# A two-layer transformer on one Trainium2 chip: softmax attention run from the last tile down with one expert's unit inside it, statistics on ScalarE at the first network's end, and weight pieces, head order and residual loads changed

## The chip, the cores and the metric

The kernel runs on the 8 cores of one Trainium2 chip. Every core does the same work on a batch element of its own, and the cores exchange nothing. The time is that of the slowest core, in microseconds (us) on the device. A core has five engines that this text names: TensorE (PE; its weight loads are PEld), VectorE (DVE), ScalarE (ACT), GpSimd (POOL) and SyncE (SP). GpSimd and SyncE issue most of the DMA transfers.

## What is computed

One batch element is a matrix x of 2048 rows (tokens) and 1024 columns. Four parts follow each other, each with a residual add:

```python
x = x + layernorm(L0_attn(layernorm(x)))   # softmax attention, causal, values mixed over 3 neighbours
x = x + layernorm(L0_ffn(layernorm(x)))    # 1024 -> 4096 -> 1024, Gelu, weights rounded to -1, 0, 1
x = x + layernorm(L1_attn(layernorm(x)))   # linear attention with a decay
x = x + layernorm(L1_ffn(layernorm(x)))    # the two parts below

# L1_ffn, first part: one softmax attention, its q, k, v and output mixed over 8 experts by rw
n1 = LN(x); rw = gating(n1)
q, k, v = (einsum('btc,ech,bte->bth', n1, w, rw) for w in (q_proj, k_proj, v_proj))
attn = softmax(causal(q @ k.T * scale)) @ v
hs = x + einsum('bth,ehc,bte->btc', attn, o_proj, rw)
# second part: 8 dense experts of 1024 -> 1024 -> 1024, mixed by rw2
n2 = LN(hs); rw2 = gating(n2)
inter = gelu(einsum('btc,eci->btei', n2, w1))
out = hs + einsum('btei,eic,bte->btc', inter, w2, rw2)
```

## The kernel before

Each engine has its own program, a list of instructions in fixed order that wait for each other by semaphores. So an instruction that waits holds up everything behind it on its engine. Tokens are handled in 16 tiles of 128 rows. Matmuls are in bf16, mostly 128 x 128 weights against 512 columns, eight of them (over 1024 inputs) to one result.

**V stage** (about 0 to 108 us). TensorE computes v in four token groups of eight column groups, fc = 0 to 7, eight matmuls each (`v_group`, L433; a row of the trace may join two groups). For the tiles of the next token group ScalarE applies the layer norm (`n_apply`, out n0t, L1517) after the evicts of fc 0, 2, 4, 6, and TensorE transposes the result after fc 1, 3, 5, 7 (`n_transposes`, L423); VectorE copies it to n_fm.

**First attention** (220 to 391 us), `for it in range(NT + 1)`. Per tile: scores (ps_s), row maximum on VectorE (smx), Exp on ScalarE (P), transposes on TensorE (ps_at), evict on ScalarE (PT, L1580), product with the values (ps_o, L587), then VectorE's o_sb (L1196), statistics, the residual add into xin, statistics again. ScalarE also adds up the absolute values of the first network's weights, 64 tiles `wabs` of 128 x 1024 (`abs_sum`, L1511): `abs_tiles(it)` says which of them come at the end of iteration it, three in iterations 0 and 1 and two after that. The residual rows xin are loaded ahead of the loop, all four buffers at once.

**First network** (391 to 910 us), 32 steps n (8 chunks of 512 hidden units by 4 token groups). In each, `ffn_inner` (L665, Gelu on ScalarE as hf) and `ffn_outer` (L695); VectorE adds ps_y into X (L1276). The last chunk is n = 28 to 31, and there each finished tile gets its layer norm and residual: `y_stats` (VectorE, L1053 and L1234), the root on GpSimd, `x2_make` (VectorE, L1240, with the residual rows xr loaded back), and `n3_stats` for the four tiles that the next block begins with. ScalarE evicts the set-up products of the next block in between (`l1_setup_evict`, L1624 to 1628).

**Second attention block** (910 to 1207 us): linear attention tile by tile from the last tile down, and behind it the projections of the expert attention (`proj_unit`, L720, 8 experts a tile, 128 units k in all). Their weights wqkv are loaded by GpSimd (`moa_weights(e)`, three DMAs for each expert e), 0 to 4 at the first network's end and 5 to 7 behind it.

**Softmax attention of the experts** (1207 to 1401 us), `for it in range(NT + 5)`, one software pipeline in which TensorE does, for different tiles: scores of tile it (L975), transposes of P of tile it-1 (`pt_block`, L926), `o_proj` of tile it-3 (L938, 16 matmuls in two halves), gate values of tile it-5 (L843), transposes of asc of tile it-2 (L999), the product with v of tile it-1 (L1008), transposes of the normalised rows tmh of tile it-4 into ps_n2m (L1016). ScalarE's order in an iteration is: evict PT (L1749), tmh (L1756), Exp (L1762), afm (L1769), evict q_fm (L1774, eight pieces; semaphore s_e7), and in every fourth iteration, once four tiles have gate values, the gating's Exp (L1710). Tile it has 128 (it+1) columns of scores, so tiles get wider. `op_b`, the 8 output projections, is loaded by one DMA of 2048 KB after the last projection unit. In the last four iterations, it = 17 to 20, the first unit of the experts' network is begun (`moe_inner_part`).

**Experts' network** (1401 to 2303 us), 32 units n (expert n // 4, token group n % 4): `moe_inner(n)` (L954, four parts of two halves, Gelu on ScalarE as hm, L1742) and `moe_outer(n)` (L1033, four tiles of two halves); VectorE adds ps_m times the gate into X2 (L1494).

## Time and profile before

| | |
|---|---|
| median of 3 runs | 2301.88 us (2301.31 to 2302.03) |
| profiled execution, its own time | 2304.73 us |
| its span on the slowest core (core 7) | 2303.2 us |
| spans of the 8 cores | 2286.8 to 2303.2 us |
| mean granted TensorE clock | 0.963 to 0.968 of full speed |
| TensorE busy | 2076.8 us, 90% |
| VectorE, ScalarE, GpSimd busy | 1116.7, 769.3, 325.1 us |

The trace is of core 7. Busy time is time in which an engine executes; register, branch and semaphore instructions and the issue of DMAs are not counted as busy. A timeline row begins with the start and the duration in us, then engine, line, operation, output<-inputs, shapes and how many instructions are joined (x16), and in brackets how long the engine was idle before it and on what it waited.
### The profile page before, as it was taken

The numbers are of one execution on the slowest core, as the hardware profiler recorded it, in microseconds if no ns is written. First come the engines' busy times: TensorE is split into PE (matmuls) and PEld (weight loads), VectorE is DVE, ScalarE is ACT, GpSimd is POOL, SyncE is SP. The second block draws the span as 40 slices with busy tenths as digits, with TensorE's granted clock in tenths as the row PEclk, the third lists the DMA queues.
The fourth block names the chain that finished last, engine by engine and source line by source line (L and its number), as shares of the span: only waits on it lengthen the run. The fifth ranks groups of instructions, "written<-read, shape, count | busy, mean of one in ns | idle before, by whom it ended". The sixth has DMA issues, their size and how long they took to land.

```text
span 2303.2 us, 34431 instructions; the slowest of 8 cores (2286.8 to 2303.2 us)
## 1 busy us (share of the span) xinstructions
PE 2076.8 (90%) x11906; PEld 1045.8 (45%) x11906; DVE 1116.7 (48%) x1887; ACT 769.3 (33%) x1146; POOL 325.1 (14%) x729
## 2 busy tenths in 40 slices
PE   5997798999999985699986679999999999999996
PEld 2544354444444432366653444444444444444442
DVE  4465766666666657677755652222222222222255
ACT  3466664433333321455515663111111111111122
POOL 3200433100000034434310110000000000000033
PEclk9999899999999997699998989999999999999998
DMA  9447954522222284400007004222222222221134
GB/s 214 62 136 212 281 177 139 119 73 74 74 74 74 65 92 99 75 38 38 32 16 110 1 2 73 37 38 37 37 37 37 37 37 37 37 43 31 37 112 144
DMA packets 91324, 177.95 MB, mean 77 GB/s; under 512 B 31596, under 2 KB 36756, under 8 KB 91156
## 3 DMA queue, kind: packets, MB, share of 16 engines
q0 software_dynamic: 57200, 66.67, 16.8%
q1 hardware_dynamic: 33956, 109.08, 15.3%
q8 instruction: 101, 1.65, 0.3%
q14 instruction: 67, 0.55, 0.1%
HBM read 199.88 MB, written 25.17 MB: 98 GB/s over the span
## 4 chain that ended last, share of the span: by engine, by line
PE 78%; DVE 6%; issue 5%; DMA 4%; ACT 4%; POOL 2%; DVEq 0%; POOLq 0%; ACTq 0%; SPq 0%
PE ps_m L1033 18%; PE ps_h L665 9%; PE ps_i5a L954 9%; PE ps_i5b L954 9%; PE ps_y L695 9%; PE ps_pj L720 6%; PE ps_o L587 2%; PE ps_s L561 2%; PE ps_om L938 2%; PE ps_qkv L433 2%; PE ps_qkv L481 2%; DMA wv_b<-L_attn_W_qkv 1%; DVE bst L1053 1%; PE ps_w L624 1%; PE ps_qkv L463 1%
## 5 line engine op out<-in xcount | busy, mean ns | idle before, releaser
L1494 DVE SCALAR_TENSOR_TENSOR X<-ps_m,rw_tm,X 128x512 f32<-128x512 f32 x256 | 190.9, 750 | 651.0 <-PE ps_m L1033 651.0
L1033 PE MATMUL ps_m<-w2b,hm 128*128 128x512 bf16 x2048 | 447.6, 379 | 1.9 <-DVE X L1494 1.9
L1033 PEld LDWEIGHTS ps_m<-w2b,hm 128*128 128x128 bf16 x2048 | 200.1, 98 | 244.3 <-issue 3.3
L695 PE MATMUL ps_y<-w2c,hf 128*128 128x512 bf16 x1024 | 232.7, 385 | 25.2 <-DVE X L1276 25.2
L1742 ACT ACTIVATE hm<-ps_i5a 128x1024 bf16<-128x1024 f32 x64 | 65.6, 1025 | 536.0 <-PE ps_i5a L954 536.0
L954 PE MATMUL ps_i5a<-q_fm,w1b 128*128 128x512 bf16 x1024 | 237.6, 386 | 7.6 <-ACT hm L1742 7.6
L665 PE MATMUL ps_h<-q_fm,w1c 128*128 128x512 bf16 x1024 | 238.3, 385 | 1.4 <-ACT w1c L1614 1.4
L954 PE MATMUL ps_i5b<-q_fm,w1b 128*128 128x512 bf16 x1024 | 231.4, 379 | 1.7 <-ACT hm L1742 1.7
L1276 DVE TENSOR_TENSOR X<-X,ps_y 128x512 f32<-128x512 f32 x224 | 152.5, 687 | 127.5 <-PE ps_y L695 127.3
L1636 ACT ACTIVATE hf<-ps_h,b_pp 128x512 bf16<-128x512 f32 x128 | 88.2, 689 | 327.6 <-PE ps_h L665 327.5
L720 PE MATMUL ps_pj<-wqkv,n1b 128*128 128x384 bf16 x1024 | 183.7, 328 | 9.1 <-DVE v_tm L1304 5.8
L695 PEld LDWEIGHTS ps_y<-w2c,hf 128*128 128x128 bf16 x1024 | 99.1, 99 | 145.0 <-issue 35.3
L954 PEld LDWEIGHTS ps_i5a<-q_fm,w1b 128*128 128x128 bf16 x1024 | 101.5, 99 | 133.1 <-issue 16.6
L954 PEld LDWEIGHTS ps_i5b<-q_fm,w1b 128*128 128x128 bf16 x1024 | 100.1, 98 | 122.2 <-issue 2.2
L665 PEld LDWEIGHTS ps_h<-q_fm,w1c 128*128 128x128 bf16 x1024 | 100.0, 99 | 117.0 <-issue 8.6
L720 PEld LDWEIGHTS ps_pj<-wqkv,n1b 128*128 128x128 bf16 x1024 | 95.8, 98 | 65.2 <-issue 13.0
L1742 ACT ACTIVATE hm<-ps_i5b 128x1024 bf16<-128x1024 f32 x64 | 65.6, 1026 | 146.7 <-PE ps_i5b L954 146.7
L1189 DVE SCALAR_TENSOR_TENSOR wtb<-tw,taus,thr 128x1024 bf16<-128x1024 f32 x64 | 82.2, 1284 | 11.3 <-DVE thr L1186 11.1
L1053 DVE BATCH_NORM_STATS2 bst<-X 128x6 f32<-128x512 f32 x128 | 81.9, 681 | 3.9 <-DVE X L1276 1.7
L1299 DVE SCALAR_TENSOR_TENSOR acc<-ps_pj,rw_tm,acc 128x384 f32<-128x384 f32 x96 | 59.2, 616 | 41.1 <-PE ps_pj L720 40.6
L587 PE MATMUL ps_o<-C_tm,PT 128*128 128x512 bf16 x272 | 65.0, 395 | 13.9 <-ACT PT L1580 13.7
L938 PE MATMUL ps_om<-op_b,afm 128*128 128x512 bf16 x256 | 64.9, 401 | 13.3 <-DMA op_b<-L_ffn_o_proj 9.5
(321 smaller groups left out, 2399.7 us busy)
## 6 DMA issues: line engine op xcount, KB each, us to landing
wabs<-L_ffn_W SPq DMA_DIRECT2D x64, 512.0 KB, 5.4
tw<-L_ffn_W SPq DMA_DIRECT2D x64, 512.0 KB, 3.9
w1b<-L_ffn_w POOLq DMA_DIRECT2D x8, 2048.0 KB, 15.4
w2b<-L_ffn_w POOLq DMA_DIRECT2D x8, 2048.0 KB, 15.2
xs<-L_attn_x SPq DMA_DIRECT2D x8, 1024.0 KB, 11.9
xin<-L_attn_x POOLq DMA_DIRECT2D x16, 512.0 KB, 7.1
x_sc<-xin POOLq DMA_DIRECT2D x16, 512.0 KB, 6.3
xr<-x_sc SPq DMA_DIRECT2D x16, 512.0 KB, 4.6
```

The costliest lines, as they stand in the source:

```text
L587: ins = t.matmul(ps_o[:, half * 512:(half + 1) * 512], PT1[:, j * 128:(j + 1) * 128], C_tm[:, j * D + half * 512:j * D + (half + 1) * 512] ...
L665: ins = t.matmul(ps_h[ic][:], w1c[c % 2][:, dc * 512 + ic * 128:dc * 512 + (ic + 1) * 128], act_fm[:, dc * T + g_ * 512:dc * T + (g_ + 1) ...
L695: ins = t.matmul(ps_y[k % 3][:], hf[n % 2][:, ic * 512 + u * 128:ic * 512 + (u + 1) * 128], w2c[c % 2][:, ic * 1024 + half * 512:ic * 1024 ...
L720: ins = t.matmul(ps_pj[k % 2][:, 0:384], n1b[p // 4 % 2][:, cc * 512 + (p % 4) * 128:cc * 512 + (p % 4 + 1) * 128], wqkv[:, e * 3072 + cc ...
L938: ins = t.matmul(ps_om[:, half * 512:(half + 1) * 512], afm[i % 2][:, e * 128:(e + 1) * 128], op_b[:, e * 1024 + half * 512:e * 1024 + (ha ...
L954: ins = t.matmul(ps_i5[ipr % 2][:, half * 512:(half + 1) * 512], w1b[:, o + cc * 1024 + ic * 128:o + cc * 1024 + (ic + 1) * 128], act_fm[: ...
L1033: ins = t.matmul(ps_m5[k % 4][:], hm[n % 2][:, ic * 512 + u * 128:ic * 512 + (u + 1) * 128], w2b[:, o + ic * 1024 + half * 512:o + ic * 10 ...
L1053: ins = v.bn_stats(bst[:, 12 * u + 6 * half:12 * u + 6 * half + 6], src[:, half * 512:(half + 1) * 512])
L1276: v.tensor_add(dd, dd, ps_y[k % 3][:]).then_inc(s_yadd, 1)
L1494: v.scalar_tensor_tensor(dd, ps_m5[k % 4][:], rw2_tm[:, i * 8 + e:i * 8 + e + 1], dd, ALU.mult, ALU.add).then_inc(s_mev, 1)
L1636: s.activation(hf[n % 2][:, ic * 512:(ic + 1) * 512], ps_h[ic][:], AF.Gelu, bias=b1_pp[:, c * 4 + ic:c * 4 + ic + 1]).then_inc(s_hev, 1)
L1742: s.activation(hm[n % 2][:, ipr * 1024:(ipr + 1) * 1024], ps_i5[ipr % 2][:], AF.Gelu).then_inc(s_mg, 1)
```

## The change

It has five parts. (1) In the V stage n_apply comes at fc 0, 1, 3, 4 and the transposes at fc 2, 3, 5, 6. (2) In the first attention abs_tiles gives 2 tiles in iteration 0, none in 1, 2 in 2, 3 in each of 3 to 6, then 2. The loads of xin 0 and 1 are issued as soon as part of the projections is done, 2 and 3 a little later. (3) At the first network's end the statistics of the first 12 finished tiles move from VectorE to ScalarE (`y_sum`, Identity with a row sum; `y_square`, Square with a row sum; GpSimd turns them into mean and root), x2_make moves to n = 29 to 31, n3_stats to n = 30 and 31, and the loads of wqkv are split: expert 0 first, 1, 2, 3 one ahead of each group of four roots, 4 and 5 in iteration 0 of the next block, 6 and 7 in iterations 1 and 2. (4) The last projection tile takes its experts in the order 2, 3, 4, 5, 0, 1, 6, 7, so that op_b, which lies where some of wqkv was, is loaded in four pieces after units 121 to 124; the first o_proj waits for all four. (5) The softmax attention goes from tile 15 down to tile 0, so tiles get narrower. Unit 0 of the experts' network (expert 0, now token group 3) is put into its iterations: one inner part in each of it = 8 to 11 and two outer halves in each of 12 to 15, with VectorE's adds. The last four iterations now hold inner parts of unit 1, and the loop behind begins at unit 2. hm has three buffers.

The core of the diff:

```diff
     def abs_tiles(it):
-        a = NQ + 2 * it + min(it, 2)
-        return range(a, min(64, a + (3 if it < 2 else 2)))
+        if it < 2:
+            return range(NQ, NQ + 2) if it == 0 else range(0)
+        a = NQ + 2 * it - 2 + min(max(it - 3, 0), 4)
+        return range(a, min(64, a + (3 if 3 <= it < 7 else 2)))
+    def moe_group(n):
+        return 3 - n if n < 4 else n % 4
+    def inner_psum(n, ipr):
+        return ps_i5[1 if n == 0 else ipr % 2]
+    def outer_psum(k):
+        return ps_mf[k % 2] if k < 8 else ps_m5[k % 4]
+    def expert(k):
+        return (2, 3, 4, 5, 0, 1, 6, 7)[k % 8] if k >= 120 else k % 8
...
-                if tg < 3 and fc % 2 == 1:
-                    n_transposes(4 * tg + 4 + fc // 2)
+                if tg < 3 and fc in (2, 3, 5, 6):
+                    n_transposes(4 * tg + 4 + (2, 3, 5, 6).index(fc))
...
         def moe_inner_part(n, ipr):
...
+            if n == 0:
+                if ipr == 0:
+                    t.wait_ge(s_e7, 4)
+                    t.wait_ge(s_ex, 8)
+                else:
+                    t.wait_ge(s_mg, k)
...
         for it in range(NT + 5):
             if it < NT:
-                i = it
+                i = 15 - it
...
+            if 8 <= it < 12:
+                moe_inner_part(0, it - 8)
+            elif 12 <= it < 16:
+                moe_outer_unit(2 * (it - 12))
+            j = it - 1
+            if 0 <= j < NT:
+                pt_block(j, 0)
...
-        for n in range(1, 32):
+        for n in range(2, 32):
             moe_inner(n)
-            moe_outer(n - 1)
-        moe_outer(31)
+            for x in range(8):
+                moe_outer_unit(8 * (n - 1) + x)
...
# VectorE, first network, step n, tile u
-                x = 4 * (n - 28) + u
-                if 28 <= n < 31:
-                    v.wait_ge(s_yadd, 8 * n + 2 * u + 2)
-                    y_stats(x)
-                    if x > 0:
-                        x2_make(x - 1)
-                elif n == 31:
-                    n3_stats(u)
+                if n >= 29:
+                    x2_make(4 * (n - 29) + u)
+                if n == 30 and u >= 2:
+                    v.wait_ge(s_x2y, 4)
+                    n3_stats(u - 2)
+                if n == 31 and u < 2:
+                    n3_stats(u + 2)
...
# ScalarE, end of step n of the first network, and of an iteration of the attention
+            if n >= 29:
+                x = 4 * (n - 29)
+                y_sum(x)
+                y_sum(x + 1)
+                y_square(x)
...
-            if 0 <= i < NT and i % 4 == 3:
-                gate_exp(1, i - 3)
+            j = it - 5
+            if 0 <= j < NT and j % 4 == 3:
+                gate_exp(1, 15 - j)
+            if 8 <= it < 12:
+                moe_gelu(0, it - 8)
             if it > NT:
-                moe_gelu(0, it - NT - 1)
+                moe_gelu(1, it - NT - 1)
...
# GpSimd
+        g.wait_ge(s_qp, 48)
+        xin_load(0)
+        xin_load(1)
         g.wait_ge(s_qp, 80)
-        g.wait_ge(s_abs, NQ)
-        for i in range(4):
-            xin_load(i)
+        g.wait_ge(s_ct, 48)
+        xin_load(2)
+        xin_load(3)
...
-        for e in range(5):
-            moa_weights(e)
-        for x in range(12):
+        moa_weights(0)
+        for x in range(0, 12, 4):
+            moa_weights(1 + x // 4)
+            y_mean(x)
...
+        for x, (e0, e1) in enumerate(((0, 1), (1, 4), (4, 7), (7, 8))):
+            g.wait_ge(s_pj, 121 + x)
+            g.dma_start(out=op_b[:, e0 * 1024:e1 * 1024].rearrange("p (e c) -> p e c", c=1024),
```

Where instructions stand. On TensorE, one iteration of the softmax attention before (scores of tile 10, which has 11 blocks):

```order
L975 MATMUL ps_S<-qk_fm 128x512 x2
L975 MATMUL ps_S<-qk_fm 128x384
L977 MATMUL ps_S<-mneg,idbf 128x128
L926 MATMUL ps_T<-idbf,P_155 128x128 x8
L938 MATMUL ps_om<-op_b,afm_160 128x512 x8
L926 MATMUL ps_T<-idbf,P_155 128x128 x2
L938 MATMUL ps_om<-op_b,afm_160 128x512 x8
L843 MATMUL ps_ag<-q_fm 128x128 x8
L845 MATMUL ps_ag<-sim_b,q_fm 128x8 x8
L999 MATMUL ps_T<-idbf,asc_157 128x128 x8
L1008 MATMUL ps_ag<-v_tm,PT_156 128x128 x10
L1016 MATMUL ps_n2m<-idbf,tmh_161 128x128 x8
```

And iteration 9 now (scores of tile 6):

```order
L1039 MATMUL ps_S<-qk_fm 128x512
L1039 MATMUL ps_S<-qk_fm 128x384
L1041 MATMUL ps_S<-mneg,idbf 128x128
L980 MATMUL ps_i5b<-q_fm,w1b 128x512 x8
L958 MATMUL ps_T<-idbf,P_154 128x128 x8
L970 MATMUL ps_om<-op_b,afm_159 128x512 x16
L980 MATMUL ps_i5b<-q_fm,w1b 128x512 x8
L875 MATMUL ps_ag<-q_fm 128x128 x8
L877 MATMUL ps_ag<-sim_b,q_fm 128x8 x8
L1071 MATMUL ps_T<-idbf,asc_158 128x128 x8
L1080 MATMUL ps_ag<-v_tm,PT_156 128x128 x8
L1088 MATMUL ps_n2m<-idbf,tmh_162 128x128 x8
```

Two inner halves (ps_i5b) have come in, one ahead of the transposes of P and one ahead of the gate values, and the tile has fewer blocks. On ScalarE, the same loop before:

```order
L1774 ACTIVATE q_fm<-ps_n2m,lnw_pp 128x128 x8
L1749 ACTIVATE PT_156<-ps_T 128x896
L1756 ACTIVATE tmh_162<-X_92,nmH,rsH 128x1024
L1762 ACTIVATE P_155,rsum<-ps_S,smx 128x1024
L1769 ACTIVATE afm_160<-ps_T 128x1024
L1774 ACTIVATE q_fm<-ps_n2m,lnw_pp 128x128 x8
```

And now:

```order
L1860 ACTIVATE q_fm<-ps_n2m,lnw_pp 128x128 x8
L1825 ACTIVATE hm_166<-ps_i5b 128x1024
L1833 ACTIVATE PT_156<-ps_T 128x896
L1840 ACTIVATE tmh_161<-X_92,nmH,rsH 128x1024
L1847 ACTIVATE P_154,rsum<-ps_S,smx 128x768
L1854 ACTIVATE afm_159<-ps_T 128x1024
L1860 ACTIVATE q_fm<-ps_n2m,lnw_pp 128x128 x8
```

The Gelu (hm) stands behind the evict of q_fm and ahead of the next evict of PT. On ScalarE at the end of the first network, from the evict of Amat (set-up) on, before:

```order
L1626 ACTIVATE Amat<-ps_wf 128x256
L1636 ACTIVATE hf_97<-ps_h,b_pp 128x512
L1626 ACTIVATE BTm<-ps_wf 128x256
```

And now:

```order
L1687 ACTIVATE Amat<-ps_wf 128x256
L1695 ACTIVATE tmc_119,ysum<-X_92 128x1024 x2
L1700 ACTIVATE tmc_119,ysq<-X_92,nY 128x1024
L1695 ACTIVATE tmc_119,ysum<-X_92 128x1024
L1700 ACTIVATE tmc_119,ysq<-X_92,nY 128x1024
L1695 ACTIVATE tmc_119,ysum<-X_92 128x1024
L1700 ACTIVATE tmc_119,ysq<-X_92,nY 128x1024 x2
L1709 ACTIVATE hf_97<-ps_h,b_pp 128x512
L1687 ACTIVATE BTm<-ps_wf 128x256
```

Eight passes over 128 x 1024 stand between one step's last evict and the next step's first Gelu (hf).

## Rows read from the trace of the kernel before

**Rows 1.** The page: busy time by engine; the chain that ended last, by engine

```profile
PE 2076.8 (90%) x11906; PEld 1045.8 (45%) x11906; DVE 1116.7 (48%) x1887; ACT 769.3 (33%) x1146; POOL 325.1 (14%) x729
...
PE 78%; DVE 6%; issue 5%; DMA 4%; ACT 4%; POOL 2%; DVEq 0%; POOLq 0%; ACTq 0%; SPq 0%
```

**Rows 2.** Windows: us; busy PE, PEld, DVE, ACT, POOL; granted clock; DMA; GB/s

```profile
219.70:266.00 46.30, 25.90 (x144) 13.26 (x145) 27.97 (x48) 29.25 (x55) 17.23 (x36) 0.82 0.94 281
832.00:915.70 83.70, 53.78 (x215) 21.46 (x212) 59.57 (x95) 10.59 (x17) 33.88 (x55) 0.85 0.69 116
940.00:960.00 20.00, 11.99 (x76) 7.76 (x76) 9.75 (x20) 8.93 (x18) 9.56 (x24) 0.50 0.07 27
1206.80:1237.50 30.70, 15.55 (x97) 8.07 (x97) 12.41 (x24) 8.25 (x18) 3.13 (x6) 0.72 0.97 148
1237.50:1271.10 33.60, 26.12 (x257) 16.13 (x258) 22.42 (x45) 28.22 (x53) 4.05 (x12) 1.00 0.32 54
1271.10:1362.50 91.40, 64.02 (x620) 40.72 (x618) 59.82 (x132) 60.72 (x104) 10.55 (x28) 0.93 0.01 1
1401.00:2303.00 902.00, 874.45 (x4033) 394.75 (x4031) 236.47 (x336) 148.88 (x144) 48.90 (x110) 0.99 0.24 52
```

**Rows 3.** Waits of PE, 39.95 to 92.7: us in total, times, longest

```profile
PE ps_tr L423 <- ACT n0t L1517: 3.7, 8, 0.6
PE ps_qkv L433 <- DVE n_fm L1069: 2.7, 3, 1.1
```

**Rows 4.** ScalarE's wait for weight loads; VectorE's timeline at tiles 0 and 3

```profile
ACT wabs L1511 <- DMA wabs<-L_ffn_W: 12.9, 6, 2.7
...
231.34 1.28 DVE L1196 SCALAR_TENSOR_TENSOR o_sb<-D_tm,npii,ps_o 128x1024 f32<-128x1024 bf16 x1 [6.57 <-PE ps_o L587]
...
257.97 1.25 DVE L1196 SCALAR_TENSOR_TENSOR o_sb<-D_tm,npii,ps_o 128x1024 f32<-128x1024 bf16 x1
```

**Rows 5.** End of the first network: waits, and one add, statistics, wide Identity

```profile
PE ps_y L695 <- DVE X L1276: 25.2, 10, 8.6
...
DVE X L1240 <- DMA xr<-x_sc: 13.0, 2, 6.8
...
896.77 1.28 DVE L1276 TENSOR_TENSOR X<-X,ps_y 128x512 f32<-128x512 f32 x2
898.22 1.29 DVE L1053 BATCH_NORM_STATS2 bst<-X 128x6 f32<-128x512 f32 x2 [0.17 <-DVE X L1276]
...
935.54 1.15 ACT L1688 ACTIVATE tmd<-X,nmX 128x1024 bf16<-128x1024 f32 x1 [1.03 <-DVE X L1377]
```

**Rows 6.** GpSimd's first issue of a weight load; TensorE in the second block

```profile
911.56 0.96 POOL L1893 DMA_DIRECT2D wqkv<-L_ffn_q_proj  x1 [0.89 <-issue]
...
936.20 0.22 PE L811 MATMUL ps_sa<-STm,p_tm 128*128 128x128 bf16 x1 [2.40 <-POOL qd L1949]
```

**Rows 7.** TensorE's timeline in the softmax attention

```profile
1224.62 5.12 PE L938 MATMUL ps_om<-op_b,afm 128*128 128x512 bf16 x16 [9.51 <-DMA op_b<-L_ffn_o_proj]
...
1280.26 0.27 PE L926 MATMUL ps_T<-idbf,P 128*128 128x128 bf16 x1 [6.18 <-ACT PT L1749]
1280.38 3.57 PE L938 MATMUL ps_om<-op_b,afm 128*128 128x512 bf16 x8
...
1305.04 0.77 PE L1008 MATMUL ps_ag<-v_tm,PT 128*128 128x128 bf16 x11 [1.10 <-DVE glst L1317]
```

**Rows 8.** ScalarE's timeline in the loop and behind it

```profile
1278.95 0.23 ACT L1710 ACTIVATE t8a<-lgall 128x32 f32<-128x32 f32 x1 [4.63 <-DVE lgall L1334]
...
1296.81 2.92 ACT L1774 ACTIVATE q_fm<-ps_n2m,lnw_pp 128x128 bf16<-128x128 bf16 x8 [1.19 <-PE ps_n2m L1016]
...
1403.91 1.28 ACT L1742 ACT_TABLE_LOAD   x1
1405.21 1.03 ACT L1742 ACTIVATE hm<-ps_i5b 128x1024 bf16<-128x1024 f32 x1
```

**Rows 9.** The chain that ended last: one outer unit group

```profile
1416.90 13.81 PE ps_m L1033 x64
```

More of the change, by code:

```diff
@@ L275, in build @@
     with ExitStack() as z:
-        ps_i5 = [ps(z, "ps_i5%s" % nm, [128, 1024], F32) for nm in "ab"]
+        ps_i5 = [ps(z, "ps_i5a", [128, 1024], F32)]
+        with ExitStack() as y:
+            ps_mf = [ps(y, "ps_mf%d" % k, [128, 512], F32) for k in range(2)]
+        ps_i5.append(ps(z, "ps_i5b", [128, 1024], F32))
         ps_m5 = [ps(z, "ps_m5%d" % k, [128, 512], F32) for k in range(4)]
@@ L962, in moe_inner, with moe_outer_unit @@
                 moe_inner_part(n, ipr)
+                moe_inner_half(n, ipr, 1)
+        def moe_outer_unit(k):
+            n, u, half = k // 8, k % 8 // 2, k % 2
+            o = (n // 4 % 2) * 8192
+            if k % 8 == 0:
+                if n % 4 == 0:
+                    t.wait_ge(s_mw2[n // 4 % 2], 16 * (n // 8 + 1))
+                t.wait_ge(s_mg, 4 * (n + 1))
+            if 2 <= k < 8:
+                t.wait_ge(s_mev, k - 1)
+            elif k >= 8:
+                t.wait_ge(s_mev, k - 3)
+            for ic in range(ND):
+                ins = t.matmul(outer_psum(k)[:], hm(n)[:, ic * 512 + u * 128:ic * 512 + (u + 1) * 128],
+                               w2b[:, o + ic * 1024 + half * 512:o + ic * 1024 + (half + 1) * 512],
+                               start=(ic == 0), stop=(ic == ND - 1))
+            ins.then_inc(s_mm, 1)
         t.wait_ge(s_qke, 16)
@@ L1010, in tensor_program @@
+            if 0 <= j < NT:
+                t.wait_ge(s_pte, cmoa[j + 1])
+                t.wait_ge(s_asc, j)
+                if j >= 4:
+                    t.wait_ge(s_nge, 16 + j - 3)
+                for b in range(16 - j):
+                    ins = t.matmul(ps_ag[:, 0:128], PT2[:, b * 128:(b + 1) * 128], v_tm[:, b * 128:(b + 1) * 128],
+                                   start=(b == 0), stop=(b == 15 - j))
                 ins.then_inc(s_pv, 1)
-            i = it - 4
-            if 0 <= i < NT:
-                t.wait_ge(s_ap7, i + 1)
+            j = it - 4
@@ L1436, in vector_program, with moe_add @@
         v.wait_ge(s_x3st, 256)
+        def moe_add(k):
+            n, u, half = k // 8, k % 8 // 2, k % 2
+            i = moe_group(n) * 4 + u
+            dd = X2[:, i * D + half * 512:i * D + (half + 1) * 512]
+            v.wait_ge(s_mm, k + 1)
+            if n >= 4:
+                before = 8 * (7 - n) + k % 8 if n < 8 else k - 32
+                v.wait_ge(s_mev, before + 1)
+            v.scalar_tensor_tensor(dd, outer_psum(k)[:], rw2_tm[:, i * 8 + n // 4:i * 8 + n // 4 + 1], dd,
+                                   ALU.mult, ALU.add).then_inc(s_mev, 1)
         for it in range(NT + 6):
```

370 lines of the change are left out of this document (197 added, 173 removed).

## The prediction

> **What bounds the kernel now.** I read the page first. The engine line has TensorE busy for 2076.8 of 2303.2 us, and the chain that ended last is TensorE for 78% of the span, with VectorE, DMA, ScalarE, GpSimd and issue behind it [rows 1]. So a gain has to be either TensorE work that goes away (this change removes none) or time in which TensorE waits. The windows, cut at the borders of the stages, show where those waits are [rows 2]. The last 902 us, the expert network, leave TensorE 27.5 us idle. The end of the first network (832 to 915.7) leaves 29.9 us idle, the start of the first attention (219.7 to 266) 20.4, and the fill of the softmax attention (1206.8 to 1237.5) 15.2. The attention loop from 1271.1 to 1362.5 leaves 27.4 of 91.4. The five edits touch exactly these places, so I price them one by one and add.
>
> **V stage (the apply and transposes of the next tiles at other column groups).** In 39.9 to 92.7 TensorE waits 3.7 us in 8 pieces for n0t from ScalarE and 2.7 us in 3 pieces for n_fm from VectorE [rows 3]. The pieces fall where the transposes of a tile come one column group (eight matmuls, 1.73) after its apply. After, two groups, 3.45, lie between each apply and its transposes, and the last tile's transposes come a group earlier, which gives VectorE that much more for n_fm. The waits are 0.4 to 1.1 each and the added cover is 1.73, so all 6.4 us go, if ScalarE, which now has two applies in a row, holds its order; **-6.4**, bounds -4 and -7.
>
> **First attention (absolute sums moved, residual loads earlier).** ScalarE waits 12.9 us in 6 pieces for the wabs loads [rows 4]. Those sums sit ahead of the first two evicts of PT in ScalarE's fixed order, so VectorE's first o_sb starts at 231.34 after 6.57 idle, and at 257.97 it has caught up with itself (no wait in the row). After, iteration 1 has no sum and the first evict is due when its transposes are. VectorE's own chain per tile is about 7.6 us where it is not waiting, so its o_sb of the tile that now starts at 257.97 would start near 251.0: 3.3, 4.8, 6.8 and 7.0 us are won at tiles 0 to 3. VectorE keeps the lead because from there on it is TensorE, with ever longer products, that sets the pace. The third sum in iterations 3 to 6 costs 1.25 of ScalarE each, in iterations where ScalarE waits for more than that later. **-7**, bounds -4 and -8. It needs the DMA engines, which are 94% busy in this window, to deliver xin as early as it is now asked for. If they don't, nothing is won (-0).
>
> **End of the first network (statistics on ScalarE, weight pieces).** TensorE waits 25.2 us in 10 pieces for VectorE's X adds, and VectorE itself waits 13.0 us in two pieces for xr, while 15 weight loads queued at once are under way [rows 5]. Twelve pairs of statistics (1.29 a pair, and 0.21) leave VectorE, 18 us, and the weight loads are spread in threes. ScalarE takes two passes over a tile for each statistic: a row of that shape is 1.15 and its read-out 0.2, so a group of four tiles is 8 x 1.25 = 10 us, and in its fixed order this block lies ahead of four Gelus and of the set-up evict that TensorE waits for. I work out a new stall of 3.95 us in n=30 and 4.9 in n=31, about 3 us at half clock after them. From 875.7 on VectorE is the limit: 16 adds at 0.60, 8 residual products at 1.20 (back to back), 4 statistics at 1.47 are 25.1, and 3 for waits on xr and the rstd, with the last pieces of n3t behind them: 906.4 instead of 915.6. **-9**, bounds 0 and -13.
>
> **Start of the second attention block.** Three weight loads each (0.89 us apiece on GpSimd's queue, 2.6 in all) now stand in iterations 1 and 2, where TensorE already waits 2.40 for GpSimd's qd [rows 6]. One of them comes through nearly whole: **+2.5**, bounds 0 and +4.
>
> **Softmax attention from the last tile down, and MoE unit 0 in it.** Two parts.
>
> *Fill.* TensorE's o_proj waited 9.51 us for op_b, whose 2048 KB came as one load late [rows 7]; now it comes in four pieces, each after a projection group, so this wait goes. But the first five iterations now are the widest. A wide iteration of the loop is 10.1 us, 2.8 of it the q_fm evict that the fill has not yet: 5 x 7.3 = 36.5 against the 30.7 of [rows 2], **+5.8** with the op_b wait already gone.
>
> *The loop from iteration 5.* Before, iterations 5 to 8 take 33.6 us and 9 to 16 take 91.4 [rows 2]; two of the latter are gating iterations of about 16.4, since TensorE's transposes wait 6.18 there for ScalarE's evict, which stands behind the gating Exp [rows 7, 8]. After: iterations 5 to 7 are wide, 10.4, 9.55, 9.45. In iteration 8 the first inner half waits for the q_fm evict (3.0 after the end of n2m): 3.0 + 10.1 + 0.4 = 13.5. Iterations 10 to 12: the next inner part has one PSUM buffer, so it waits for the Gelu of the part before, which in ScalarE's order comes after that iteration's q_fm evict: 2.92, table load 1.28, Gelu 1.03 [rows 8], so TensorE stands still until 5.4 after the end of n2m. Then follow 16 inner matmuls 3.45, transposes 0.45, o_proj 3.45, gates 0.65, afm's transposes 0.45, a wait of 0.7 (1.10 in the wide rows [rows 7]), PV 0.5, n2m 0.45: 10.1. The idle stretch costs clock: eight matmuls took 3.57 after 6.18 idle, and sixteen took 5.12 after 9.51 idle where 3.45 is the full-clock price (16 of the 64 in 13.81 [rows 9]). I charge 1.6: 17.1 each. In iteration 9 the Gelu stands behind the gating Exp, which came 7.85 after the end of n2m (1278.95 against 1271.1): 10.4 + 10.2 + 2.3 = 22.9. Iteration 13 is a gating iteration with two outer units in its idle part, 14.2; 14 and 15 are 10.1 each (3.45 of outer units on a narrow tile, no Gelu); 16 is 7.8. The sum is 159.3 against 125.0: **+34.3**. Eight more table loads are in it, of which half lie on TensorE's path.
>
> *What comes back.* The tail stays (its inner part is now unit 1). Behind the loop, 61 blocks of 13.81 stand instead of 63 [rows 9]: **-27.6**. Net of the part: 5.8 + 34.3 - 27.6 = **+12.5**, bounds 0 and +20 short of the rival below. So the interleave, as ordered here, pays for 27.6 us of matmul work with 34.3 us, since the time it fills is not the time TensorE idled in.
>
> **Sum:** -6.4 - 7 - 9 + 2.5 + 12.5 = -7.4. The profiled execution took 2304.73 us (span 2303.2), so 2297.3 for it; it lies 2.85 above the median of the runs, 2301.88, from which I take the same 7.4: **2294.5**. The bounds of the five terms, added as squares, are 12 above and 13 below; I take three quarters of that for this case alone, 2284 to 2304.
>
> **A rule that speaks against the interleave.** A table load is 1.28 us here, for each change between Exp and Gelu [rows 8]. The Trainium skill ("ScalarE: Activation LUTs", section "Rules for kernel authors") says to do all calls of one table set before switching to the next and to budget about 2.7 us for a switch; this change alternates the sets eight more times. By the page's figure the four switches on TensorE's path would cost 1.4 us more each, an estimate, and the sum would be -1.8; the trace has 1.28 for each, so I keep -7.4.
>
> **The rivals.**
> *The interleave is covered* (0.12). If the Gelu is done long before TensorE asks for it, iterations 9 to 12 lose their waits of 4.3 and 3 x 6.4: 23.5 us less, 2271. For it: ScalarE is idle a third of the loop (60.72 of 91.4 busy [rows 2]). Against it: the order is fixed, and the q_fm evict stands ahead of the Gelu.
> *The end of the network wins nothing* (0.10). The set-up evicts behind ScalarE's 10 us blocks stall TensorE as long as VectorE did; the xr loads still come late. 0 for -9: 2303.5, no change.
> *The DMA engines don't follow in the first attention* (0.04): 2301.5, no change. For it: 94% busy, 281 GB/s.
> *A switch of function costs more than its load* (0.03). ScalarE would need to drain ahead of each load; by the rows the gap between load and Gelu is 0.02. To cost as much as a second load, 1.28 on each of four, it makes 2299.6. The skill's rule above is the reason to ask.
> *Slower: TensorE stays at the low clock in the Gelu iterations* (0.21). After a stall of 5 us in each of them TensorE is busy for 10 of 17 us, 60%. From 940 to 960 it was busy 60% too, and the granted clock was 0.50 throughout [rows 2]. Then each of iterations 9 to 12 has 9.3 us of matmul work at 1.2 GHz instead of 2.4: 37.2 more, less the 7.1 that I charged already: +30, 2324.6. Against it: 1271.1 to 1362.5 had 0.93 with TensorE 70% busy. The kernel is slower than before by more than 0.2% once the loop's net cost passes 24.5, that is once each of the five inner iterations takes 2.4 more than I have.
>
> **How the numbers follow.** The forecast has 0.50. It is only 2.8 us past the bound of 0.2% (4.6 us, about what a measurement of this kernel can tell from no change), so of the 0.50 I give 0.38 to faster, 0.11 to the same and 0.01 to slower. Faster: 0.38 + 0.12 = 0.50. Same: 0.11 + 0.10 + 0.04 + 0.03 = 0.28. Slower: 0.01 + 0.21 = 0.22. The range reaches from 2270, the covered case, to 2314, a third of the way into the low-clock case; about 0.15 lies above and 0.04 below. Since cases of both signs hold most of the chance, the forecast's own range, 2284 to 2304, stands beside it.
>
> **What would show each step.** V stage: no waits on n0t over 0.1 in 40 to 90. First attention: o_sb of tile 3 near 244 instead of 257.97 less the earlier start of the stage. Network's end: TensorE waits on ScalarE's set-up evicts of 4 to 5 us in n=30 and 31, no xr load over 7 us, n3t about 9 us earlier on the stage's own clock. Loop: TensorE's inner matmuls waiting for hm of ScalarE, 4.6 us in three iterations and 9.6 in one, each after a table load; n2m of iteration 16 at 196 after the loop's start (before 155.7). Wrong would make it: no wait on hm there; clock 0.5 in all of it; or waits on xin in the first attention.

## The result and the profile after

The changed kernel takes 2307.52 us, the median of 10 runs, against 2301.97 us for the kernel before: a ratio of 1.0024, 95% interval 1.0014 to 1.0034. It is slower by 0.24%, where 0.3% faster was forecast. The time lies in the range, on the other side of before.
The page of the profile after (core 3, span 2309.1 us), the busy line and the chain that ended last:

```profile
PE 2085.4 (90%) x11906; PEld 1052.0 (46%) x11906; DVE 1099.4 (48%) x1851; ACT 806.5 (35%) x1202; POOL 323.4 (14%) x744
...
PE 79%; DVE 6%; issue 6%; ACT 4%; POOL 3%; DMA 2%; DVEq 0%; POOLq 0%; ACTq 0%; SPq 0%
```

Against [rows 1], VectorE has 17 us less and ScalarE 37 us more; TensorE is busy 9 us longer for the same 11906 matmuls (one weight load for each), at a mean granted clock of 0.956 against 0.964. The balance stays hidden in these lines. It shows when the span is cut at TensorE's first or last row of each stage, on all eight cores. The table has medians over the cores of one profiled execution each, in us. "Fill" runs from the first scores of the softmax attention to the end of the first n2m, "loop" from there to the last n2m. By core a stage varies too: the V stage by 79.7 to 83.3 us before and 71.1 to 76.8 after, the first network by 502.9 to 511.2 and 497.0 to 500.8.

| | V stage | 1st attention | 1st network | 2nd block | fill | loop | experts |
|---|---|---|---|---|---|---|---|
| before | 81.6 | 172.9 | 509.2 | 292.5 | 28.6 | 154.6 | 894.3 |
| after | 73.9 | 165.4 | 498.7 | 301.2 | 35.2 | 192.7 | 867.1 |
| difference | -7.7 | -7.5 | -10.5 | +8.7 | +6.6 | +38.1 | -27.2 |

With 0.8 us less ahead of the V stage and 0.2 less in the rest it sums to -0.5. In these two executions the middle of the eight spans goes from 2299.9 to 2299.5 us, and the slowest, which is the metric, from 2303.2 to 2309.1. Over nine executions of the changed kernel the slowest core lies 7.4 us above the middle one on average. How much of this is the change is not settled. The kernel before, run beside the experiments on four chips, has 3.3, 4.0, 6.7 and 10.3. On the chip with 4.0, the changed kernel with 40 short instructions added (below) has 5.2, and its middle core is 1.0 us slower than that of the kernel before. One part can be placed: the second block took 291.9 to 292.6 us on the eight cores before, and takes 299.2 to 305.2 now.

The windows of core 7, the core of [rows 2], in the stretches that answer to those (us; busy PE, PEld, DVE, ACT, POOL; granted clock; DMA share; GB/s): start of the first attention, end of the first network, fill, iteration 9, iterations 10 to 12, experts.

```profile
208.30:254.70 46.40, 32.77 (x201) 17.60 (x202) 36.11 (x61) 34.96 (x63) 20.56 (x45) 0.89 0.92 289
800.00:886.80 86.80, 66.94 (x295) 28.32 (x293) 47.57 (x67) 43.91 (x72) 33.41 (x70) 0.90 0.65 106
1188.30:1222.50 34.20, 24.17 (x205) 15.84 (x206) 21.78 (x26) 16.81 (x18) 1.10 (x4) 0.80 0.90 138
1265.10:1287.90 22.80, 12.34 (x85) 6.64 (x83) 8.63 (x30) 11.00 (x17) 2.27 (x5) 0.78 0.00 1
1287.90:1339.50 51.60, 34.23 (x238) 17.92 (x236) 17.59 (x35) 31.02 (x48) 3.01 (x9) 0.80 0.00 1
1430.00:2297.30 867.30, 841.37 (x3880) 379.96 (x3878) 228.27 (x312) 139.78 (x135) 46.92 (x108) 0.99 0.25 53
```

In a stretch of the first attention as long as that in [rows 2] TensorE is now busy 32.8 us instead of 25.9, and at the end of the network 77% instead of 64%. In iterations 10 to 12 it is busy 34.2 of 51.6 us.

**Where the gains are seen.** VectorE's o_sb of tiles 0 and 3 on core 7, and the waits of TensorE for the set-up evicts and for ps_y at the network's end (core 7, page columns as in [rows 5]):

```profile
215.10 1.28 DVE L1254 SCALAR_TENSOR_TENSOR o_sb<-D_tm,npii,ps_o 128x1024 f32<-128x1024 bf16 x1 [1.33 <-PE ps_o L619]
...
237.72 1.25 DVE L1254 SCALAR_TENSOR_TENSOR o_sb<-D_tm,npii,ps_o 128x1024 f32<-128x1024 bf16 x1
```

```profile
PE ps_y L727 <- DVE X L1329: 8.2, 8, 2.4
...
PE ps_wf L676 <- ACT BTm L1687: 3.8, 1, 3.8
...
PE ps_wf L681 <- ACT Zb L1689: 3.6, 1, 3.6
```

Tile 3 follows tile 0 after 22.6 us, where [rows 4] have 26.6; 6.57 us of idle ahead of tile 0 are 1.33. The 25.2 us of waits for VectorE of [rows 5] are 8.2, and two waits for ScalarE of 3.8 and 3.6 us are new.

**Where it is lost: the start of the second block.** GpSimd's timeline on core 7. It stands still for 9.74 us ahead of the first load of expert 5 (7.6 to 13.2 us on the eight cores), and the profile shows nothing that released it:

```profile
881.93 0.90 POOL L1983 DMA_DIRECT2D wqkv<-L_ffn_v_proj  x1
892.58 0.88 POOL L1983 DMA_DIRECT2D wqkv<-L_ffn_q_proj  x1 [9.74 <-issue]
893.44 0.89 POOL L1983 DMA_DIRECT2D wqkv<-L_ffn_k_proj  x1
```

and TensorE waits for pd, which stands behind it in GpSimd's order; first that row, then the sum of such waits in the stretch:

```profile
897.22 0.59 PE L812 MATMUL ps_dh<-p_tm,pd 128*128 128x256 bf16 x2 [6.25 <-POOL pd L2037]
```

```profile
PE ps_dh L812 <- POOL pd L2037: 13.7, 3, 6.2
```

**Where it is lost: the Gelu iterations.** TensorE's second inner part to first outer unit on core 7, one row for each wait for hm:

```profile
1254.81 1.89 PE L980 MATMUL ps_i5b<-q_fm,w1b 128*128 128x512 bf16 x8 [2.76 <-ACT q_fm L1860]
...
1275.48 3.57 PE L980 MATMUL ps_i5b<-q_fm,w1b 128*128 128x512 bf16 x8 [9.92 <-ACT hm L1825]
...
1293.43 3.57 PE L980 MATMUL ps_i5b<-q_fm,w1b 128*128 128x512 bf16 x8 [5.10 <-ACT hm L1825]
...
1311.12 3.42 PE L980 MATMUL ps_i5b<-q_fm,w1b 128*128 128x512 bf16 x8 [5.43 <-ACT hm L1825]
...
1328.11 3.46 PE L1023 MATMUL ps_mf<-w2b,hm 128*128 128x512 bf16 x8 [5.21 <-ACT hm L1825]
```

ScalarE's timeline on core 7 through one of these waits shows what stands ahead of the Gelu, and the two table loads of an iteration:

```profile
1288.04 2.90 ACT L1860 ACTIVATE q_fm<-ps_n2m,lnw_pp 128x128 bf16<-128x128 bf16 x8 [0.52 <-PE ps_n2m L1088]
1290.96 1.28 ACT L1825 ACT_TABLE_LOAD   x1
1292.26 1.02 ACT L1825 ACTIVATE hm<-ps_i5b 128x1024 bf16<-128x1024 f32 x1
1297.69 0.92 ACT L1833 ACTIVATE PT<-ps_T 128x896 bf16<-128x896 bf16 x1 [4.41 <-PE ps_T L958]
...
1299.76 1.28 ACT L1847 ACT_TABLE_LOAD   x1
```

### The profile page after: what moved, and what is told of

The parts are those of the page before. It is cut to its first block, busy times and chain, and to the rows that moved or that the text cites. A ratio compares the mean times of both kernels' runs of the same rounds, so it can differ in the third digit from the quotient of the medians.

```text
span 2309.1 us, 34504 instructions; the slowest of 8 cores (2292.1 to 2309.1 us)
## 1 busy us (share of the span) xinstructions
PE 2085.4 (90%) x11906; PEld 1052.0 (46%) x11906; DVE 1099.4 (48%) x1851; ACT 806.5 (35%) x1202; POOL 323.4 (14%) x744
## 4 chain that ended last, share of the span: by engine, by line
PE 79%; DVE 6%; issue 6%; ACT 4%; POOL 3%; DMA 2%; DVEq 0%; POOLq 0%; ACTq 0%; SPq 0%
PE ps_m L1023 17%; PE ps_i5b L980 10%; PE ps_h L697 10%; PE ps_i5a L980 9%; PE ps_y L727 9%; PE ps_pj L752 6%; PE ps_o L619 3%; PE ps_qkv L465 2%; PE ps_s L593 2%; PE ps_om L970 2%; DMA wv_b<-L_attn_W_qkv 2%; DVE bst L1111 1%; PE ps_qkv L513 1%; PE ps_w L656 1%; PE ps_qkv L495 1%
## 5 line engine op out<-in xcount | busy, mean ns | idle before, releaser
L1497 DVE SCALAR_TENSOR_TENSOR X<-ps_m,rw_tm,X 128x512 f32<-128x512 f32 x248 | 185.1, 750 | 629.2 <-PE ps_m L1023 629.2
L1023 PE MATMUL ps_m<-w2b,hm 128*128 128x512 bf16 x1984 | 433.5, 379 | 1.9 <-DVE X L1497 1.9
L1023 PEld LDWEIGHTS ps_m<-w2b,hm 128*128 128x128 bf16 x1984 | 193.6, 98 | 236.9 <-issue 3.2
L980 PE MATMUL ps_i5b<-q_fm,w1b 128*128 128x512 bf16 x1056 | 245.7, 386 | 24.9 <-ACT hm L1825 22.2
L980 PE MATMUL ps_i5a<-q_fm,w1b 128*128 128x512 bf16 x992 | 230.5, 387 | 7.8 <-ACT hm L1825 7.8
L980 PEld LDWEIGHTS ps_i5a<-q_fm,w1b 128*128 128x128 bf16 x992 | 98.6, 100 | 129.5 <-issue 17.1
L1825 ACT ACTIVATE hm<-ps_i5b 128x1024 bf16<-128x1024 f32 x66 | 67.6, 1024 | 142.0 <-PE ps_i5b L980 142.0
L465 PE MATMUL ps_qkv<-n_fm,wv_b 128*128 128x512 bf16 x256 | 63.0, 397 | 10.8 <-DMA wv_b<-L_attn_W_qkv 10.8
L1572 ACT ACTIVATE wabs<-wabs 128x1024 f32<-128x1024 f32 x64 | 67.0, 1050 | 5.4 <-DMA wabs<-L_ffn_W 5.4
```

The source lines that it names most:

```text
L465: ins = t.matmul(ps_qkv[k % 3][:], wv_b[:, kc * 1024 + fc * 128:kc * 1024 + (fc + 1) * 128], n1_fm[:, kc * T + tg * 512:kc * T + (tg + 1) ...
L980: ins = t.matmul(inner_psum(n, ipr)[:, half * 512:(half + 1) * 512], w1b[:, o + cc * 1024 + ic * 128:o + cc * 1024 + (ic + 1) * 128], act_ ...
L1023: ins = t.matmul(outer_psum(k)[:], hm(n)[:, ic * 512 + u * 128:ic * 512 + (u + 1) * 128], w2b[:, o + ic * 1024 + half * 512:o + ic * 1024 ...
L1497: v.scalar_tensor_tensor(dd, outer_psum(k)[:], rw2_tm[:, i * 8 + n // 4:i * 8 + n // 4 + 1], dd, ALU.mult, ALU.add).then_inc(s_mev, 1)
L1825: s.activation(hm(n)[:, ipr * 1024:(ipr + 1) * 1024], inner_psum(n, ipr)[:], AF.Gelu).then_inc(s_mg, 1)
```

## The experiments

All ratios are to the kernel before, run on the same chip in the same job. Stage lengths are read as in the table above.

### The fifth edit undone

Attention upward, no unit in it, the rest as changed.

```diff
-                i = 15 - it
+                i = it
...
-            if 8 <= it < 12:
-                moe_inner_part(0, it - 8)
-            elif 12 <= it < 16:
-                moe_outer_unit(2 * (it - 12))
```

> The kernel before with everything of the change but its fifth part: attention goes upward again, unit 0 of the experts stays behind it; V stage, first attention, network's end with weight pieces, head order and op_b in four pieces as changed. Theory 1 (each part acts as the stage lengths of the two profiles say, and the interleave is a net loss): V stage 9 shorter, first attention 7.5 shorter, network's end 10.5 shorter, second block 8.7 longer, and the 9.5 us wait for op_b gone in the fill for at least 7 of them: about 2276. Rival (the losses sit in the spread of the cores and the weight pieces, the interleave itself costs nothing): no better than 2300.

Measured 0.9916 (0.9887 to 0.9945), 2282.92 us, 7 above the 2276 that was expected; the middle core lies at 2275.0 on average, so here too the sum of stages fits the middle core and not the slowest. Fill 20.0, loop 154.5, experts 893.6, second block 301.0. So the first four edits are worth 0.8%, with the second block's loss still in them, and the fifth costs 1.1% (1.0024 against 0.9916, from two jobs): +15.2 in the fill, +38.2 in the loop, -26.5 behind it. The fill also shows what op_b in pieces is worth: 28.6 becomes 20.0.

### Downward, without the unit

```diff
-            if 8 <= it < 12:
-                moe_inner_part(0, it - 8)
-            elif 12 <= it < 16:
-                moe_outer_unit(2 * (it - 12))
...
-        for n in range(2, 32):
+        for n in range(1, 32):
             moe_inner(n)
```

> The changed kernel without unit 0 of the experts in the attention: tiles still go from the last down, unit 0 is in the last four iterations and the loop behind begins at unit 1, as before. It parts the fifth edit in two. Theory 1 (both halves cost: downward order moves the wide tiles into the fill, the interleave pays 38 us for 27): against the run without the fifth part (fill 20.0, then 154.5) the fill is 15 longer and the rest about 6 shorter, 1.004 of that kernel, near 0.9955 of before; MoE back at 893.6. Rival (the fill is long since inner parts or their loads come early): fill back at 20, time at 0.992 of before.

Measured 0.9944 (0.992 to 0.9969), 2294.23 us. Fill 34.2, loop 147.6, experts 894.7. The order alone costs 14.2 in the fill and gives back 6.9 in the loop; the unit inside costs 192.7 - 147.6 = 45.1 in the loop and 1.0 in the fill for 27.6 behind it. Both halves cost.

### The Gelu ahead of the evict

```diff
                 s.activation(afm[j % 2][:], ps_T[:], AF.Identity).then_inc(s_ate, 1)
+            if 8 <= it < 12:
+                moe_gelu(0, it - 8)
...
-            if 8 <= it < 12:
-                moe_gelu(0, it - 8)
```

> The changed kernel with one move: in iterations 8 to 11 ScalarE does the Gelu of unit 0 ahead of the q_fm evict instead of behind it. Theory 1 (the loss of the interleave is the wait of TensorE for a Gelu that stands behind the evict and the gating's Exp): the waits of 9.9, 5.1, 5.4 and 5.2 us go, ScalarE's longer iteration gives back some 8 of them, 2288. Rival (the iteration is bound by ScalarE's total with two table loads in it, and the order doesn't matter): iterations of about 17 us stay, 2305 or more. Low-clock rival: iterations stay over 16 us with no wait for hm in them.

Measured 0.9915 (0.9891 to 0.9939), from only two executions. The loop is 168.9 instead of 192.7. On most cores iterations 10 to 12 take 12 us instead of 17, with the same eight table loads. The waits that are left, core 7:

```profile
PE ps_i5b L980 <- ACT hm L1825: 3.4, 2, 1.8
PE ps_mf L1023 <- ACT hm L1825: 1.9, 1, 1.9
```

The unit inside the loop now costs 21.3 us against 147.6 and gives 27.6: on these cores it pays. On two of eight cores (0 and 7) the loop is 172 and 174. There the granted clock from iteration 9 to 12 is 0.88 and not 0.97, and eight matmuls of an inner part take 3.3 or 3.4 us that take 1.89 on the others, after the same 1.8 us of idle. Core 7:

```profile
1295.64 3.41 PE L980 MATMUL ps_i5b<-q_fm,w1b 128*128 128x512 bf16 x8 [1.79 <-ACT hm L1825]
```

On core 1, the same place:

```profile
1300.99 1.89 PE L980 MATMUL ps_i5b<-q_fm,w1b 128*128 128x512 bf16 x8 [1.79 <-ACT hm L1825]
```

### The wqkv loads as before

```diff
-        moa_weights(0)
+        for e in range(5):
+            moa_weights(e)
         for x in range(0, 12, 4):
-            moa_weights(1 + x // 4)
...
-                moa_weights(4)
                 g.wait_ge(s_y, 256)
-                moa_weights(5)
-            if it in (1, 2):
-                moa_weights(5 + it)
+                for e in range(5, 8):
+                    moa_weights(e)
```

> The changed kernel with the loads of wqkv issued as before: experts 0 to 4 at once when the third-last step ends, 5 to 7 after the last. Theory 1 (the 8.7 us that the second block got longer come from weight issues and a stalled GpSimd there): the second block is back at 292 to 294 us, the network's end loses 0 to 6 us of its gain since the xr loads are late again: 2299 to 2305. Rival (the second block is longer since the stages before it end earlier): no change, 2307.

Measured 0.9981 (0.9969 to 0.9992), 2302.17 us. The second block is 291.7, 9.5 less, and the network's end stays at 500.2 (498.7 with the pieces). Three runs on the same chip that keep the pieces have 499.2 to 499.4. So the pieces buy 1 to 1.5 us and, with the loads that they put into the second block, cost 9.5. With this one part undone the changed kernel is no longer slower than before.

### What stops GpSimd ahead of expert 5

Four runs look for the cause of the stall. The first moves GpSimd's instructions by 40 places.

```diff
+        for x in range(40):
+            g.memset(padt[:, x:x + 1], 0.0)
         g.wait_ge(s_y, 224)
```

> The changed kernel with 40 small memsets more on GpSimd, in a stretch in which it is idle for hundreds of us, so that the same instructions lie 40 places later in its program. Theory 1 (GpSimd stands still for 7.6 to 13.2 us ahead of the loads of expert 5 because its next instructions are being fetched, behind the weight packets it has just queued): the stall goes or moves to a place without loads, the first wait of TensorE for pd falls from 6 or 7 us to about 2, and the time by some 4 to 5 us, 2303. Rival (it waits for its earlier loads to land, or for TensorE): the stall stays where it is and as long, 2307.

Measured 1.0009 (0.9998 to 1.0021). The stall is in the same place, 14.23 us on core 7. That theory fell. This run is also the nearest to a second measurement of the changed kernel, and it is not clearly slower than before. The next one places the stall with two memsets (one execution, 2310.32 us).

```diff
                 moa_weights(4)
+                g.memset(nY[:, 14:15], 0.0)
                 g.wait_ge(s_y, 256)
+                g.memset(nY[:, 15:16], 0.0)
                 moa_weights(5)
```

> The changed kernel with one small memset on GpSimd between the loads of expert 4 and the wait for TensorE's last result, and one between that wait and the loads of expert 5. It places the stall of 8 to 14 us. If it is the fetch of instructions or anything that stops the engine behind its loads, the first memset is late; if it is the wait for TensorE, the first is on time and the second late; if the load itself can't be issued, both are on time and the load is late.

GpSimd's timeline of this run, core 7:

```profile
881.88 0.90 POOL L1983 DMA_DIRECT2D wqkv<-L_ffn_v_proj  x1
882.75 0.14 POOL L2101 MEMSET nY<- 128x1 f32 x1
882.78 0.14 POOL L2103 MEMSET nY<- 128x1 f32 x1
893.20 0.88 POOL L1983 DMA_DIRECT2D wqkv<-L_ffn_q_proj  x1 [10.27 <-issue]
```

Both memsets are on time. The engine runs, TensorE's result is there, and the load itself doesn't go out. On this core expert 4's last load lands 10.8 us after its issue at 881.88, at 892.7; the next load goes out at 893.20. On all eight cores of the seven kernels that show the stall, this distance is 0.48 or 0.49 us. So the load waits for the landing. It isn't a full queue: the kernel before issues 15 such loads 0.87 us apart (824.61 to 836.73 on core 7), the first of which lands 5.8 us after its issue and the last 34.2. The third run sets three more loads ahead.

```diff
+        for x, nm in enumerate(("q_proj", "k_proj", "v_proj")):
+            g.dma_start(out=bass.AP(wqkv, 3072 + x * 128, [[24576, 128], [384, 8], [1, 128]]),
...
         moa_weights(0)
+        g.wait_ge(s_wv, 64)
```

> The changed kernel with the three loads of expert 1 issued once more ahead of the others, so that each later load has three more ahead of it on GpSimd's queue. Theory 1 (the queue wraps at a fixed number of loads and is drained there; in the changed kernel this falls on the first load of expert 5, right behind those of expert 4): the stall of 8 to 14 us moves to the first load of expert 4, with nothing under way ahead of it, and disappears; TensorE's first wait for pd falls from 6 or 7 us to some 2, 0.2% faster than the changed kernel. Rival (it hangs on expert 5's own load, or on TensorE's progress): same stall, same place.

Measured 1.0026 (1.0001 to 1.0051); the stall stays ahead of expert 5, 10.74 us on core 0 and 13.03 on core 3. The place in a count of loads isn't it either. The fourth lets expert 4's loads report to the semaphore of 5 to 7.

```diff
-                            ).then_inc(s_wq[e // 5], 16)
+                            ).then_inc(s_wq[e // 4], 16)
...
-                t.wait_ge(s_wq[0], 240)
-            if k == 5:
-                t.wait_ge(s_wq[1], 144)
+                t.wait_ge(s_wq[0], 192)
+            if k == 4:
+                t.wait_ge(s_wq[1], 192)
```

> The changed kernel with expert 4's loads counted on the semaphore of experts 5 to 7 instead of that of 0 to 3 (the projections wait accordingly). 
GpSimd's timeline, core 7:

```profile
887.03 0.90 POOL L1983 DMA_DIRECT2D wqkv<-L_ffn_v_proj  x1
888.14 0.88 POOL L1983 DMA_DIRECT2D wqkv<-L_ffn_q_proj  x1 [0.21 <-issue]
```

The stall is gone on all eight cores, TensorE's first wait for pd on core 7 is 2.05 us instead of 6.25, and the second block is 295.3 instead of 301.2. The stall hung on the semaphore that the loads report to. The edit changes one thing besides: the first semaphore now counts 12 loads and not 15, and no run parts the two. The ratio, 1.0015 (0.9995 to 1.0036), doesn't part this run from the changed kernel, so what the stall costs is read from the stage alone.

### Expert 4 with expert 3

```diff
             moa_weights(1 + x // 4)
+            if x == 8:
+                moa_weights(4)
...
-                moa_weights(4)
                 g.wait_ge(s_y, 256)
```

> The changed kernel with expert 4's loads issued with those of expert 3, 25 us ahead, and 5, 6 and 7 where the change has them. It parts the 9.5 us that the second block loses: with nothing under way the stall can't occur, what is left are the issues in iterations 1 and 2. Theory 1: the second block at 296 (half of the 9.5), the time 0.2% under that of the changed kernel. Rival (all of the loss is in iterations 1 and 2, the stall is hidden): it stays at 301.

Measured 1.001 (0.9994 to 1.0026). The second block is 296.0, as expected, but the network's end is 503.9, 5.2 longer: TensorE waits there 9.8 us for VectorE on core 7, 5.7 of it at once. The 0.2% that was expected can't be told from this ratio. Between them the two runs part the 9.5 us: 5 to 6 are the stall, and 3.6 to 4.3 are left. These go with the issues in iterations 1 and 2, which no run takes out alone: right behind those of iteration 2 TensorE waits for pd, on core 7

```profile
928.51 0.59 PE L812 MATMUL ps_dh<-p_tm,pd 128*128 128x256 bf16 x2 [5.99 <-POOL pd L2037]
```

and 2.50 us at this place with the loads as before.

### Parts put together

Upward, no unit inside, the loads as before: the first, second and fourth edits, and of the third the statistics only.

```diff
-        moa_weights(0)
+        for e in range(5):
+            moa_weights(e)
```

> The kernel before with V stage, first attention, statistics on ScalarE, head order and op_b in four pieces, but the wqkv loads as before and the attention upward with no interleave. Theory 1 (parts add up): 9.5 us less than the run without the fifth part, 0.9875 of before, the second block at 292. Rival (with the loads at once, the xr rows are late and the network's end gives back its 10 us): 0.992.

Measured 0.988 (0.9847 to 0.9913), 2279.75 us. It beats the kernel before by 1.2%, and the changed one by 1.4% if the ratios of the two jobs are divided. Network's end 501.3, second block 291.8, fill 19.8.

Both repairs of the changed kernel, Gelu ahead and loads as before:

```diff
                 s.activation(afm[j % 2][:], ps_T[:], AF.Identity).then_inc(s_ate, 1)
+            if 8 <= it < 12:
+                moe_gelu(0, it - 8)
...
-        moa_weights(0)
+        for e in range(5):
+            moa_weights(e)
```

> The changed kernel with both repairs, the Gelu ahead of the q_fm evict and the wqkv loads as before. Parts add up: 0.9915 less 9.5 us, 0.9875 of before. Rival: no better than either alone.

Measured 0.9892 (0.9858 to 0.9926). As good as the one above within the intervals, but the stages are 6 us worse: fill 34.5 against 19.8, loop 172.3 against 154.5, experts 867.0 against 893.6. The loop is 172 or 174 on six of the eight cores here, with a granted clock of 0.88 from iteration 9 to 12, and 168 or 169 on two. So the unit inside costs 24.7 against 147.6 for 27.6: with this clock it pays 3 us, and the downward order costs more than that.

Upward, experts 0 to 3 in pieces, 4 with 3, 5 to 7 together, against the kernel at the head of this part:

```diff
-        for e in range(5):
-            moa_weights(e)
+        moa_weights(0)
         for x in range(0, 12, 4):
+            moa_weights(1 + x // 4)
+            if x == 8:
+                moa_weights(4)
```

> As the kernel with up order and the loads as before, but experts 0 to 3 in pieces at the network's end as in the change, expert 4 with 3, and 5 to 7 together after the last step. Theory 1 (only the loads that the change put into the second block cost): the network's end keeps 499 and the second block 292, 1.5 to 2 us better than with the loads at once, 0.987 of before. Rival (pieces cost or gain nothing at all): 0.988.

Measured 0.9909 (0.9869 to 0.9949). The second block is 292.2, but the network's end is 503.4, no better than with the loads at once. This way of placing the loads gains nothing. It doesn't speak against pieces as such, since expert 4's loads with expert 3's lengthened that stage by 5.2 us in the run further up as well.

Upward, loads as before, and xin loaded as before too:

```diff
+        g.wait_ge(s_abs, NQ)
+        for i in range(4):
+            xin_load(i)
```

> As the kernel with up order and the loads as before, but xin loaded as before the change, so that of the second edit only the move of the absolute sums is left. Theory 1 (ScalarE's sums ahead of the first evicts were the wait): the first attention keeps at least 5 of its 7.5 us, 166 to 168. Rival (early xin rows did it, ScalarE waited for wabs behind their packets): 171 to 173.

Measured 0.9884 (0.9831 to 0.9937), first attention 165.7, as with the early loads (164.8). The place of the sums did it; the earlier xin rows did at most 1 us.

Upward, and the third edit undone altogether:

```diff
-            v.wait_ge(s_yr, y_var_no(x))
+            v.wait_ge(s_yr, x + 1)
...
-            if n >= 29:
-                x = 4 * (n - 29)
-                y_sum(x)
-                y_sum(x + 1)
-                y_square(x)
...
+                if 28 <= n < 31:
+                    v.wait_ge(s_yadd, 8 * n + 2 * u + 2)
+                    y_stats(x)
```

> As the kernel with up order, but with the third edit undone altogether: statistics on VectorE, loads as before. Theory 1 (moving the statistics is worth 8 to 10 us by itself): the network's end is back at 509, 0.992 of before. Rival (that stage got shorter by other things): 501, 0.988.

Measured 0.9898 (0.9848 to 0.9949), network's end 503.5 (500.5 to 508.7 by core) against 497.5 and 501.3 with the statistics on ScalarE. On core 2 the waits for VectorE are already down from 23.0 to 15.8 us with the third edit undone:

```profile
PE ps_y L701 <- DVE X L1282: 15.8, 9, 4.5
```

So 2 to 6 of the 10.5 us are the statistics, and 5.7 are there with the whole third edit undone. Where these come from stays open. It may be when the xr rows land, which differs from core to core (VectorE waits 4.8 us for them on core 2 and 11.0 on core 0, in the kernel before 9.7 and 11.5); no run varies it alone.

## Why the prediction was wrong, point by point

**V stage, -6.4.** Right in its mechanism, and more: -7.7, beyond the bound of -7. TensorE's waits for n0t and n_fm are gone on core 7. ScalarE held its order with two applies in a row.

**First attention, -7.** Right: -7.5. The sums were the cause, as stated. The condition that nothing is won unless the DMA engines deliver xin early was wrong: with xin loaded as before the gain stays.

**End of the first network, -9.** The size is near, -10.5, and so are the new stalls: 3.95 and 4.9 forecast, 3.8 and 3.6 measured. But the size is partly luck. The statistics are 2 to 6 us of it, the weight pieces 1.5 at most, and 5.7 came with the third edit undone, from something that the prediction didn't name.

**Start of the second block, +2.5. This step failed.** It measured +8.7, twice its upper bound of 4. The prediction counted the issues in iterations 1 and 2, and what goes with them is 3.6 to 4.3. What it put at nothing is that GpSimd would not issue expert 5's loads while expert 4's were under way: 5 to 6 us. No row of the trace before could show it, since there expert 5's loads come 75 us behind expert 4's; but moving a load next to another brought them together, and this was a place to put a bound of one landing, 8 to 14 us of GpSimd.

**Fill and loop, +5.8 and +34.3.** The mechanism is as forecast, step by step; the sizes were low by 0.8 and 3.8. The iterations 8 to 16 were forecast as 13.5, 22.9, three of 17.1, 14.2, 10.1, 10.1 and 7.8; on core 7 they are 13.6, 22.8, 17.4, 17.3, 16.9, 15.0, 11.8, 9.9 and 8.1. The waits for hm were forecast as 9.6 once and 4.6 three times, and are 9.92, 5.10, 5.43 and 5.21. Iteration 8 is 14.9 on four cores, and iteration 14, taken as 10.1, took 11.8. The prediction also netted the op_b wait against the wide tiles and so did not say that the downward order alone costs 14 to 15 us in the fill. Behind the loop, -27.6 forecast, -27.2 measured.

**The rivals.** The low clock through all Gelu iterations didn't come: the granted clock there is 0.78 to 0.80 and not 0.50, and the slow matmuls behind each wait are those that the sum had charged. The interleave wasn't covered; with the Gelu moved, the loop lost 23.8 us, where the rival had 23.5. By the prediction's own numbers 2314 lies two thirds of the way from 2294.5 into the low-clock case (2324.6), not a third. The Trainium skill's rule ("ScalarE: Activation LUTs", section "Rules for kernel authors", do all calls of one table set before switching) is not what decided: each load took 1.28 us, as in the rows before, and with the same eight loads the loop is 24 us shorter once the Gelu stands ahead of the evict. What decided was what the Gelu stood behind.

**The sum.** The terms as measured come to -0.5 instead of -7.4: +6.2 from the second block, +4.6 from fill and loop, +0.4 behind it, and -4.3 from the first three terms and the 1.0 outside the stages. So with every term set right it gives no change, and the slowest core is 5.5 us slower. The prediction took a sum of stages to hold for the slowest core. In the two profiled executions the slowest core lies 9.6 us above the middle one after the change and 3.3 before, but this distance also differs by chip, and the two kernels were not run on one chip to compare it. The stall's length, 7.6 to 13.2 us by core, is one part that can be named; yet the run with upward order and the loads as before, which has no such stall, has 7.0, where the kernel before beside it has 3.3. What makes up these last 6 us stays open.

## What to carry to other kernels

Work put into a pipeline fills idle time only if what it waits for comes before the idle stretch in its own engine's order; write down for each inserted instruction what stands ahead of it on the other engine. Moving one Gelu ahead of one evict, in four iterations, took 24 us off the loop. Before a load is moved next to another, ask what it will find under way. And where the time is that of the slowest of eight cores, read the stages on all eight, and compare the distance from the middle core to the slowest only on one chip.
